# Making the low half of a pair in two GpSimd instructions in place of one

### Which function is being tuned?

```python
u = (g - mean) / sqrt(var + eps)               # groups of 4 channels
k1 = bidir_pad(ssm_kernel(A0, C0, dt0))        # one filter row per channel and axis
k2 = bidir_pad(ssm_kernel(A1, C1, dt1))
y = irfft2(rfft2(u) * (fft(k1) x rfft(k2)))    # separable 2-D convolution
out = x + y + D * u
```

### Which lines change?

A pair has two channels, and each channel has two of the four blocks in the second axis of `xl[:, n % 4]`. The one instruction over 128x1024 elements becomes two over 128x512, one for each channel. The semaphore `xl_done` is raised by the second of them only.

```diff
                 if n >= 4:
                     pool.wait_ge(s1_done, n - 3)
-                pool.tensor_tensor(xl[:, n % 4], u_sb[:, n % 4], xh[:, n % 4], ALU.subtract).then_inc(xl_done, 1)
+
+                for i in range(2):
+                    of = slice(2 * i, 2 * i + 2)
+                    ins = pool.tensor_tensor(xl[:, n % 4, of], u_sb[:, n % 4, of], xh[:, n % 4, of], ALU.subtract)
+                ins.then_inc(xl_done, 1)
                 if U >= 4:
                     pool.wait_ge(stored[U % 4], 16 * (U // 4))
```

### Where does the old version spend its time?

The page is one execution under the profiler, slowest core; times in us unless marked ns, Lnnn a source line. Parts: engine busy times, 40 slices in busy tenths (PEclk is TensorE's granted clock), DMA queues, the critical chain, the costliest instruction groups (busy, mean ns, idle before and its releaser), DMA issues.

```text
span 751.9 us, 17506 instructions
## 1 busy us (share of the span) xinstructions
PE 712.0 (95%) x6792; PEld 621.1 (83%) x6792; DVE 586.0 (78%) x1077; ACT 554.7 (74%) x724; POOL 608.9 (81%) x782
## 2 busy tenths in 40 slices
PE   1389999999999999999999999999999999999997
PEld 0268888888888888888888888888888888888886
DVE  8896889777977789687887779777896878775544
ACT  4899669966697767966799666976679667676651
POOL 3189998999789996999869997899959996877770
PEclk9999999999999999999999999999999999999999
DMA  8465675977668875878758776688758787755443
GB/s 318 157 170 182 223 270 168 320 246 245 206 232 278 276 226 176 280 239 268 237 185 281 253 236 219 229 280 262 233 184 272 234 281 231 230 163 169 137 142 117
DMA packets 134739, 170.15 MB, mean 226 GB/s; under 512 B 2944, under 2 KB 68736, under 8 KB 134656
## 3 DMA queue, kind: packets, MB, share of 16 engines
q1 hardware_dynamic: 134656, 169.03, 69.8%
HBM read 101.39 MB, written 67.63 MB: 225 GB/s over the span
## 4 chain that ended last, share of the span: by engine, by line
PE 74%; ACT 8%; DVE 6%; POOL 5%; issue 5%; DMA 1%; SPq 0%; ACTq 0%; POOLq 0%; DVEq 0%
PE y_ps L696 37%; PE z_ps L678 35%; ACT u_sb L558 2%; POOL xl L423 2%; ACT zh L573 2%; POOL t_sb L427 1%; DVE t_sb L829 1%; DVE zl L816 1%; ACT osc L521 1%; PE gen_ps L721 1%; POOL ang L370 1%; ACT L521 1%; ACT u_sb L496 1%; DMA W<-v_rows 0%; PE st_ps L656 0%
## 5 line engine op out<-in xcount | busy, mean ns | idle before, releaser
L696 PE MATMUL y_ps<-W,zh 128*128 128x256 f16 x2048 | 345.5, 273 | 5.0 <-DVE t_sb L829 4.6
L678 PE MATMUL z_ps<-W,xh 128*128 128x256 f16 x2048 | 345.9, 274 | 2.6 <-POOL xl L423 2.0
L423 POOL TENSOR_TENSOR xl<-u_sb,xh 128x1024 f16<-128x1024 f32 x128 | 273.7, 2139 | 22.0 <-ACT xh L565 22.0
L678 PE MATMUL z_ps<-W,xl 128*128 128x256 f16 x1024 | 279.4, 273 | 0.0
L816 DVE SCALAR_TENSOR_TENSOR zl<-z_ps,zh 128x512 f16<-128x512 f32 x256 | 164.5, 684 | 147.0 <-ACT zh L573 146.9
L696 PE MATMUL y_ps<-W,zl 128*128 128x256 f16 x1024 | 277.5, 271 | 0.0
L696 PEld LDWEIGHTS y_ps<-W,zh 128*128 128x128 f16 x2048 | 195.1, 96 | 37.0 <-DVE zl L816 5.9
L678 PEld LDWEIGHTS z_ps<-W,xh 128*128 128x128 f16 x2048 | 199.3, 98 | 29.4 <-issue 2.0
L573 ACT ACTIVATE zh<-z_ps 128x1024 f16<-128x1024 f32 x128 | 130.0, 1016 | 125.2 <-PE z_ps L678 125.2
L427 POOL TENSOR_SCALAR t_sb<-x_sb,t_coef 128x512 f32<-128x512 f32 x256 | 200.0, 791 | 0.0
L829 DVE SCALAR_TENSOR_TENSOR t_sb<-y_ps,y_bc,t_sb 128x512 f32<-128x512 f32 x256 | 180.4, 742 | 6.0 <-PE y_ps L696 4.9
(11 more groups left out here) (130 smaller groups left out, 395.2 us busy)
## 6 DMA issues: line engine op xcount, KB each, us to landing
x_sb<-in_x SPq DMA_DIRECT2D x64, 1024.0 KB, 5.5
out<-t_sb SPq DMA_DIRECT2D x63, 1024.0 KB, 5.5
W<-v_rows SPq DMA_DIRECT2D x31, 1032.0 KB, 8.6
out<-t_sb SPq DMA_DIRECT2D x2, 512.0 KB, 2.8
W<-v_rows SPq DMA_DIRECT2D x4, 129.0 KB, 3.1
W<-v_rows SPq DMA_DIRECT2D x1, 516.0 KB, 5.0
v_rows<-v SPq DMA_DIRECT2D x32, 16.0 KB
c_in<-in_coefs SPq DMA_DIRECT2D x1, 256.0 KB, 2.8
```

The source lines that it names most:

```text
L423: pool.tensor_tensor(xl[:, n % 4], u_sb[:, n % 4], xh[:, n % 4], ALU.subtract).then_inc(xl_done, 1)
L678: ins = pe.matmul(z_ps[:, n % 2, i, L * t:L * t + L], u[:, n % 4, 2 * i + s, t, :], W[:, g % 2, row + half, s:s + L], start=n_mm == 0, sto ...
L696: ins = pe.matmul(y_ps[:, i, L * s:L * s + L], z[:, n % 2, 2 * i + t, s, :], W[:, w, row + half, t:t + L], start=n_mm == 0, stop=n_mm == 5)
```

### What were the times without the change?

| | before |
|---|---|
| median of 3 runs | 753.81 us (753.79 to 754.28) |
| the profiled execution | 753.67 us |
| its span | 751.9 us |
| TensorE matmul busy | 712.0 us (95%) |
| GpSimd busy | 608.9 us (81%), 782 instructions |
| VectorE busy | 586.0 us (78%) |
| ScalarE busy | 554.7 us (74%) |
| `xl` on GpSimd, 128x1024 | 128 instructions, 273.7 us, 2139 ns each |
| `t_sb` on GpSimd, 128x512 | 256 instructions, 200.0 us, 791 ns each |

### What was expected?

TensorE, busy 95% of the span, was taken to bound the kernel, with GpSimd setting the pace at the start. 753.8 + 1.2 us at the start, the rest into idle time, gave 755.0 us; range 753.8 to 757.0 us.

### Faster or slower?

The kernel now needs 0.55% more time.

| | before | after |
|---|---|---|
| median | 754.0 us (8 runs, 753.74 to 756.17) | 758.46 us (8 runs, 757.40 to 760.27) |
| ratio | | 1.0055, 95% interval 1.0041 to 1.0069 |
| the profiled execution, its span | 753.67 us, 751.9 us | 759.10 us, 757.3 us |
| GpSimd busy | 608.9 us | 626.2 us |
| TensorE busy | 712.0 us | 711.4 us |

The kernel became slower by 0.55%. The eight times of after lie in two groups of four, 757.40 to 757.84 us and 759.07 to 760.27 us, with the median between them; the profiled execution belongs to the second.

A forecast was written before the change was run, and what follows sets the result against it.

The forecast's parts named there:

- The fixed part of an instruction: GpSimd, one more instruction for each of 128 pairs: 0.13 to 0.18 us each, from its products of 128x512 and 128x256.
- The start: 57.55 to about 100.5 us, GpSimd sets the pace: eight extra instructions on the path, 8 x 0.15 = 1.2 us.
- eight `xl` that were counted at 2.10 us each: GpSimd's xl instructions on the chain of waits at the start, before the chain goes to ScalarE at 100.57 us.
- the other 120 pairs' added work: Off the path: about 18 us more GpSimd work, nearly all into idle time; 2.0 us idle per four pairs against 0.6 added.
- The way to a slower kernel that was named: One group without slack in each of seven later parts, while tables are made: 7 x 0.6 + 1.2 = 5.4 us, 759.2 us.

### Why was the prediction wrong?

The forecast was 755.0 us, no change; the kernel measured 758.46 us, and the range ended at 757.0 us. The main cause is that each extra GpSimd instruction, 0.14 us, makes GpSimd late where others depend on it at once. At the start, where GpSimd sets the pace, this costs 1.6 us. In five later places it reaches TensorE through VectorE, whose float32 tensor_scalar stands there until GpSimd's `xl` has ended: 14 extra instructions, ten of them just ahead of these places, cost 1.7 us alone, while 98 extra instructions in the other later pairs cost 0.65 us, which is not clear of the noise. The two costs make 1.64 + 1.72 = 3.36 us, and the lower four of the eight times of the change (757.58 us in the middle) lie 3.35 us over the 754.23 us of 31 runs of the kernel before. In the profiled run, one of the other four, a stretch of TensorE at half clock adds 1.65 us; that it does so in the rest of them is inferred.

- The fixed part of an instruction, forecast at 0.13 to 0.18 us: right. Two halves take 2.27 us where the whole took 2.13 us, 0.14 us more.
- The start, forecast at 1.2 us on the chain of waits: right for GpSimd's part up to the last Newton step there (GpSimd's refinement of the reciprocal root, once for four pairs of channels), 1.3 us, but it stopped there. VectorE behind it added 0.4 us, as it again ended a fixed time behind GpSimd. With the cut in the first 16 of the 128 pairs alone the kernel took 755.9 us in the lower half of its runs, 1.6 us over the kernel before. One of the eight `xl` that were counted at 2.10 us each stood on that chain for 0.06 us only (at 81.09 us); GpSimd was late by all eight extra instructions all the same.
- The step that failed is the claim that the other 120 pairs' added work would nearly all go into GpSimd's idle time ahead of the Newton steps. That idle time was there and took nearly all of the cost of the 98 pairs. But it comes once for each four pairs, and a delay counts from the moment it arises until it is taken up. Within a group of four VectorE meets GpSimd: in each of five parts of 16 pairs its tensor_scalar ended 0.15 us behind the end of `xl`, before and after the change. In the part read closely, two extra instructions before that point moved it by 0.29 us, and VectorE, which had no slack there, passed it on: TensorE's second product, `y_ps`, waited 0.30 us where it had not waited before. In the sum this term was zero and measured 1.9 us. The rows that told of it were in the trace of the kernel before: a tensor_scalar of 128x256 took 2.00 us on VectorE under an `xl` of 2.13 us, where two of 128x512 took 0.88 us together.

```profile
100.78 2.00 DVE L836 TENSOR_SCALAR osc<-ang,phase 128x256 f32<-128x256 f32 x1
...
107.65 0.88 DVE L836 TENSOR_SCALAR osc<-ang,phase 128x512 f32<-128x512 f32 x2
```
```profile
100.50 2.13 POOL L423 TENSOR_TENSOR xl<-u_sb,xh 128x1024 f16<-128x1024 f32 x1
```

- The way to a slower kernel that was named, groups of four pairs without slack at the Newton steps, came true in small and is not the main mechanism. Four such steps in a row before the change, and the middle two of them after it:

```profile
228.59 0.19 POOL L397 TENSOR_TENSOR nw<-r 128x2 f32<-128x2 f32 x1 [1.18 <-DVE r L807]
250.21 0.19 POOL L397 TENSOR_TENSOR nw<-r 128x2 f32<-128x2 f32 x1 [0.43 <-DVE r L807]
271.49 0.19 POOL L397 TENSOR_TENSOR nw<-r 128x2 f32<-128x2 f32 x1 [0.64 <-DVE r L807]
296.59 0.19 POOL L397 TENSOR_TENSOR nw<-r 128x2 f32<-128x2 f32 x1 [5.32 <-DVE r L807]
```
```profile
254.28 0.19 POOL L397 TENSOR_TENSOR nw<-r 128x2 f32<-128x2 f32 x1
275.48 0.19 POOL L397 TENSOR_TENSOR nw<-r 128x2 f32<-128x2 f32 x1
```

Two of the four have lost their slack, the first waits 0.83 us and the last 5.33 us, and the step at 254.28 us starts 0.15 us behind the end of VectorE's estimate in place of 0.08 us. But with the cut in two pairs of each 16 alone those waits were unchanged (78.3 us in 30 waits) and the kernel lost 1.7 us all the same; with the cut in the other 14 of each 16 they shrank as with the change, and it lost 0.65 us at most. The time that this way gave, 759.2 us, lies close to the profiled 759.10 us by coincidence: it was 1.2 + 4.2 us, and the trace has 1.7 us at the start, 1.9 us in the five places and 1.65 us from the clock.
- TensorE's clock was left out. In the profiled run it fell to half for 3.4 us on matmuls that everything waited for, 4.46 us in place of 2.81 us for 24 of them. The gap between the two groups of times, with the change and with the cut in the first 16 pairs alone, is of that size; that it is this stretch in the other runs is inferred. The mean granted clock of each run bears it out in part: with the cut in the first 16 pairs the six upper times have 0.994 to 0.998 and the six lower 0.998 to 1.000, but with the change the groups overlap (0.995 to 0.997 and 0.996 to 0.999), as a low stretch can also fall where little hangs on it. Four of 8 runs of the change are in the upper group, 6 of 12 with the first 16 pairs cut; 1 of 12 and 2 of 12 with only later pairs cut, and 2 of 31 of the kernel before, lie more than 1 us over the rest. The delay at the start, which lengthens TensorE's stand there from 1.27 to 1.96 us, so goes with more of such times; but the kernel with `xl` whole and a pad instruction behind it had a stand of 1.87 us and one such time in six. What decides it stays open.

No run took VectorE's tensor_scalar away from these places. That VectorE waits for GpSimd there rests on the fixed distance of the ends, on where the extra instructions cost time and where not, and on the kernel that kept `xl` whole and held GpSimd 0.12 us longer with a pad instruction (a memset of 128x96 that nothing reads): it took 757.35 us, as the change does in its lower group.

### What carries over to other kernels?

Idle time of an engine takes up added work only from the place where it lies: ask who meets that engine between the addition and the next idle time, also without a semaphore. Where VectorE runs float32 tensor_scalar beside GpSimd, put the records of both side by side; if VectorE's always end a fixed time after GpSimd's, GpSimd's ends are part of VectorE's path. And an average of waits says little when one group of four has 5.3 us and the other three 0.4 to 1.2 us.

### What did the runs show that was not expected?

- In the five later places a VectorE tensor_scalar of 128x256 took 0.45 to 0.46 us before the change and 0.72 to 0.89 us after it, according to where GpSimd's instruction ended: it ended 0.15 us behind `xl`, and behind a memset of 0.18 us as well. The scalar_tensor_tensor that follows it ended 0.27 us behind GpSimd's `t_sb`.
- The granted clock fell to 0.51 for 3.4 us shortly after TensorE had stood for 1.96 us, and in two other kernels it did not after stands of 1.95 and 1.87 us at the same place.
